# Comparing source keys in the message pass instead of in the attention edge pass

### What is the reference?

```python
# layer 0, attention over the edges (and self loops)
logits  = leaky_relu(a_src[src] + a_dst[dst], 0.2)
e       = exp(logits - segment_max(logits, dst)[dst])
agg     = segment_sum(h[src] * (e / segment_sum(e, dst)[dst])[:, :, None], dst)
# layer 1, message pass
e   = mish(nodes[src] + edges @ W_e_k + W_e_b)
agg = segment_sum(e, dst)
# layer 2: x_i = variables[src]; agg = segment_sum(relu(...), src)
```

### What was edited?

The object `Ranks` for the source keys, with its DMA of the key row and its stage on DVE, is taken out of `attention_edges` and made in `message_edges`, where its counts are used. There it stands two groups behind the indices and one group ahead of `keep`, between `keep` and `hots` in the list of DVE's stages. `keep` now waits for the counts of its group by a semaphore.

```diff
-    def keep(self, dve):
+    def keep(self, dve, ranks):
         def stage(g, q, m):
             done(dve, self.s_pick, g * self.n + self.n - 1)
+            done(dve, ranks.s_rank, g)
...
 # message_edges
-        pl = Places(ph, w, a, t, s, 0, SLOTS, by_act=True)
+        pl, rk = Places(ph, w, a, t, s, 0, SLOTS, by_act=True), Ranks(ph, a, s, 0, SLOTS, s["before"])
...
-            pipelined(sp, [(ph.load(sp, [ph.s_idx, ph.s_goal, ph.s_k]), 0), (second, 0), (pl.load(sp), 0)], GROUPS, 4)
+            pipelined(sp, [(ph.load(sp, [ph.s_idx, ph.s_goal, ph.s_k]), 0), (second, 0), (pl.load(sp), 0), (rk.load(sp), 0)], GROUPS, 4)
...
-            pipelined(dve, [..., (ph.goals(dve), 3), (pl.keep(dve), 3), (pl.hots(dve), 1)], GROUPS, 4)
+            pipelined(dve, [..., (ph.goals(dve), 3), (pl.keep(dve, rk), 3), (rk.ranks(dve), 2), (pl.hots(dve), 1)], GROUPS, 4)
...
 # attention_edges
-        rk = Ranks(ph, a, s, 0, SLOTS, s["before"])
...
-            pipelined(sp, [(ph.load(sp, [ph.s_idx, ph.s_goal, ph.s_k]), 0), (ph.zero(sp, t["sum_dst"], w["zeros"]), 0), (rk.load(sp), 0)], GROUPS, 4)
+            pipelined(sp, [(ph.load(sp, [ph.s_idx, ph.s_goal, ph.s_k]), 0), (ph.zero(sp, t["sum_dst"], w["zeros"]), 0)], GROUPS, 4)
...
             pipelined(dve, [(ph.indices(dve), 0), (exponents, 3), (finish, 5), (logits, 1), (ph.flags(dve, s_d), 2), (maximum, 2), (weighed, 3),
-                            (ph.goals(dve), 3), (scan, 4), (rk.ranks(dve), 1)], GROUPS, 4)
+                            (ph.goals(dve), 3), (scan, 4)], GROUPS, 4)
```

More of the change, by code:

```diff
@@ L1503, in scan @@
                                              ph.sums[:, 1 - b, BLK - 1:BLK], ALU.mult, ALU.add).then_inc(ph.s_scan, 1)
-            pipelined(dve, [(ph.indices(dve), 0), (pl.picks(dve, (0, 1)), 3), (mish, 5), (scan, 5), (numerator, 4), (weigh_argument, 4), (clip, 3), (ph.flags(dve, ph.s_scan), 3), (pl.picks(dve, (2, 3)), 3), (ph.goals(dve), 3), (pl.keep(dve), 3), (pl.hots(dve), 1)], GROUPS, 4)
+            pipelined(dve, [(ph.indices(dve), 0), (pl.picks(dve, (0, 1)), 3), (mish, 5), (scan, 5), (numerator, 4), (weigh_argument, 4), (clip, 3), (ph.flags(dve, ph.s_scan), 3), (pl.picks(dve, (2, 3)), 3), (ph.goals(dve), 3), (pl.keep(dve, rk), 3), (rk.ranks(dve), 2), (pl.hots(dve), 1)], GROUPS, 4)
         @block.scalar
```

### What does the profiler show before the change?

One profiled execution on the slowest core, in us unless ns is written; L12 is line 12 of the kernel. 1 busy time (PEld: TensorE's weight loads), 2 busy tenths in 40 slices (PEclk: granted clock), 3 DMA queues, 4 the chain that ended last, 5 costly groups with the idle time before them and its releaser, 6 DMA issues. The chain is left out here.

```text
span 4405.8 us, 84033 instructions
## 1 busy us (share of the span) xinstructions
PE 2997.1 (68%) x17474; PEld 2329.5 (53%) x17474; DVE 3214.4 (73%) x12307; ACT 2240.0 (51%) x5694; POOL 2943.8 (67%) x2650
## 2 busy tenths in 40 slices
PE   5318886455454559977777769999999677553432
PEld 4217775222222237756555558888888455332321
DVE  7619996777777748876777758888887699765554
ACT  7417775111111116658777746666666444354443
POOL 0354444777777757756777767777777566477777
PEclk9759998555555559989999989999999899855555
DMA  3149998333333328873333234444443799732221
GB/s 29 52 121 312 308 307 252 90 86 93 89 97 91 98 77 283 282 227 75 85 90 91 70 119 154 152 153 153 152 154 130 210 282 288 195 70 67 67 65 57
DMA packets 780735, 635.93 MB, mean 144 GB/s; under 512 B 309152, under 2 KB 589983, under 8 KB 780628
## 3 DMA queue, kind: packets, MB, share of 16 engines
q1 hardware_dynamic: 705364, 499.14, 39.0%
q0 software_dynamic: 75264, 135.68, 11.1%
HBM read 356.51 MB, written 288.47 MB: 146 GB/s over the span
## 5 line engine op out<-in xcount | busy, mean ns | idle before, releaser
L1365 POOL DMA_INDIRECT F_got<-t_att,F_index x392 | 457.3, 1167 | 141.7 <-issue 118.3
L686 POOL DMA_INDIRECT t_by_dst<-A_prec,A_place x196 | 198.2, 1011 | 254.4 <-DVE A_prec L655 222.4
L1209 PE MATMUL C_psO<-k_w,C_r 128*128 128x128 f32 x3136 | 366.2, 275 | 0.0
L1209 PEld LDWEIGHTS C_psO<-k_w,C_r 128*128 128x128 f32 x3136 | 358.1, 192 | 0.0
L1392 POOL DMA_INDIRECT G_got<-t_x,G_index x196 | 239.8, 1224 | 133.8 <-DVE G_index L1275 86.7
L1365 POOL DMA_INDIRECT J_got<-t_x,J_index x196 | 221.7, 1131 | 105.8 <-issue 56.7
L673 POOL DMA_INDIRECT C_prec<-t_ptr,C_pindex x196 | 230.1, 1174 | 81.5 <-issue 53.5
L1374 POOL DMA_INDIRECT t_sum_dst<-F_rows,F_goal x196 | 226.7, 1157 | 66.2 <-issue 57.1
L1365 POOL DMA_INDIRECT F_got<-t_x,F_index x196 | 206.8, 1055 | 92.7 <-issue 49.4
L1408 PE MATMUL J_psK<-k_ident,J_rec 128*128 128x128 f32 x196 | 51.7, 417 | 296.2 <-ACT J_kr L1431 278.5
L2037 PE MATMUL F_psV<-k_ident,F_v 128*8 128x128 f32 x196 | 49.6, 407 | 293.9 <-DVE F_m L1959 254.2
(11 more groups left out here) (330 smaller groups left out, 10914.6 us busy)
## 6 DMA issues: line engine op xcount, KB each, us to landing
t_att<-A_o SPq DMA_DIRECT2D x98, 288.0 KB
t_x<-B_xo SPq DMA_DIRECT2D x98, 260.0 KB, 3.2
C_x<-t_x SPq DMA_DIRECT2D x98, 260.0 KB, 2.6
t_x<-C_xo SPq DMA_DIRECT2D x98, 260.0 KB
t_x<-C_xp SPq DMA_DIRECT2D x98, 260.0 KB, 2.1
G_xd<-t_x SPq DMA_DIRECT2D x98, 260.0 KB, 4.7
A_x<-in_x SPq DMA_DIRECT2D x98, 256.0 KB
t_gat<-A_o SPq DMA_DIRECT2D x98, 256.0 KB
```

The costliest lines, as they stand in the source:

```text
L686: self.nc.gpsimd.indirect_dma_start(self.table, bass.IndirectOffsetOnAxis(ap=self.place[:, m, j:j + 1], axis=0), self.rec[:, m, j, :], Non ...
L1209: last = nc.tensor.matmul(psO[:, j * P:(j + 1) * P], r[:, b, k, j * P:(j + 1) * P], w["w2"][:, k, :], start=(k == 0), stop=(k == 3))
L1365: nc.gpsimd.indirect_dma_start(self.got[k][:, m, j, :], None, x, bass.IndirectOffsetOnAxis(ap=self.index[:, m, k, j:j + 1], axis=0), bound ...
```

### How long did it take before?

| what | value |
|---|---|
| time, median of 3 runs | 4424.22 us (4423.14 to 4429.6) |
| the profiled execution's own time | 4407.59 us |
| span of its trace | 4405.8 us |
| busy share of the span: PE, DVE, ACT, POOL | 68%, 73%, 51%, 67% |
| mean granted TensorE clock | 0.802 of full speed |
| first and last scatter of the attention edge pass | between 800 and 850 us, between 1600 and 1650 us |
| first and last scatter of the message pass | between 2000 and 2050 us, between 2500 and 2600 us |

### What was predicted before the run?

POOL was taken to bound both passes, so moving DVE's comparisons counted 0 us in each; filling and draining, 2 to 4 us added and 2 given back, made +1 us: 4425 us predicted, range 4404 to 4446.

### Faster or slower?

Run time stayed within half a per cent, down by 0.16%.

The changed kernel took 4421.10 us (median of 20 runs), the kernel before 4429.05 us (median of 20 runs beside them): ratio 0.9984, 95% interval 0.9977 to 0.9991. By the ratio that is 7 us faster, with an interval of 4 to 10 us (the medians are 8 us apart). The profiled execution of the kernel before was the fastest of all that this kernel had (4407.59 us), so the spans of the two traces (4405.8 and 4418.1 us) stand in the wrong order; lengths of single passes are compared instead, and only where several traces agree on them.

What follows compares the result with a forecast made beforehand.

Steps and rivals of the forecast that it cites:

- the sum of the prediction: Whole kernel: 0 us from each pass's groups, plus filling and draining, makes +1 us, 4425 us.
- The step that failed: Attention edge pass: removing the comparisons only lengthens DVE's idle time and shortens nothing, 0 us.
- The steps ahead of it: Attention edge pass: POOL is never idle, 17.0 us per group of 12; DVE is idle 4.6 us a group.
- its way to faster: Attention pass: POOL's instructions shorten when DVE does less; 0.3 us a group gives 15 us; chance of over 0.2% faster 0.22.
- the comparisons were to cost nothing: Message pass: DVE's 3.2 us idle a group exceeds the comparisons' 1.93 us, so POOL notices nothing, 0 us.
- its waits for keys and for scatters: Message pass, DVE: the wait for next keys absorbs 1.3 us, the 1.7 us wait for scatters the other 0.6.
- Filling and draining: Pipeline ends, where POOL doesn't set the pace: may add 2 to 4 us in message pass, return 2 in attention.
- The rival for slower: Message pass: one-hots 1.93 us later delay PE, then scatters; 1 us a group adds 49 us; chance of over 0.2% slower 0.22.
- The DMA of the key row: It moves between passes too; DMA engines are busy 0.34 and 0.38 of the time, so counted as nothing.

### Why was the prediction wrong?

Predicted was 1 us slower, with no step of more than 4 us; measured was 7 us faster (ratio 0.9984, interval 0.9977 to 0.9991). The time lay inside the range, but it moved the other way. That it came out so near the time of before was luck: it is what is left of some 29 us won and 24 us lost, and the sum of the prediction had neither.

**The main cause of the gain: the comparisons held up POOL's own instructions.** In the attention edge pass one gather in each group took 1.62 us instead of 1.01, because it started while DVE was in the middle of the comparisons. Without them the pass took 821.6 us instead of 850.9. With the comparisons put back alone, on key rows loaded once, it took 849.0 us; with the DMA of the key row put back alone, 822.7 us. The Trainium skill, "SBUF — State Buffer", section "Who interferes with whom", says that "a DVE instruction with two SBUF inputs contends with a GpSimd instruction that reads SBUF". The traces agree: a comparison reads two tensors from SBUF and the gather its indices, and with four sums over one tensor each at the same place (1.76 us a group, running across the start of a gather) the gather took 1.01 us and the pass 822.6 us. An addition of one tensor in SBUF and one in PSUM didn't hold up gathers either (1.01 us with 0.31 us of it left), where a multiplication of the same size over two SBUF tensors did (1.28 us with 0.40 us left).

**The step that failed** was, of DVE in the attention pass, that "taking the comparisons out lengthens that idle time and shortens nothing: 0 us". The steps ahead of it were right: POOL is never idle in that pass, and DVE has 4.6 us to spare in a group. From these it was taken that the length of POOL's instructions doesn't depend on DVE. It does, and the profile of before had the sign of it: the mean gather took 1167 ns where the median was 1011. With the comparisons gone the mean was 1096 ns, 27.8 us less over the 392 gathers. The prediction named this as its way to faster, with 0.3 us a group; it is 0.6 us.

**In the message pass the comparisons were to cost nothing, and cost 23.7 us** (572.8 to 596.5 us), in two parts.

- About 7 us come with the work. With two wide operations of the same DVE time and hardly any more instructions the pass took 580.1 us, and with the changed kernel's own loop, when it was not fetched anew, 579.2 to 580.5 us in three kernels. That DVE had 3.2 us idle in a group and needed 1.9 was right, and it did take them from its waits for keys and for scatters. In the kernel with 16 instructions ahead of the loop POOL's DMAs of that pass took 437.9 us instead of 433.5, so part of the 7 us is again longer POOL instructions. Filling and draining took part of it too, 54.6 us instead of 53.9 from the first gather to the first scatter and 47.0 instead of 44.1 from the last gather to the last scatter; that is 3.6 us, and the prediction's 2 to 4 us for this were right. What the comparisons' DMA has in it was not measured by itself.
- About 16 us are instruction fetch, of which the prediction had no step. In the changed kernel, at each jump back of DVE's loop, DVE stood still twice, 3.3 and 2.3 us in the mean (22.9/7 and 15.8/7), while 4 of the 5 packets of instructions of that turn came in (the fifth came some 18 us later). With 16 instructions that do no work put ahead of the loop the packets from 2150 to 2500 us fell from 37 to 2, the pass from 596.5 to 580.0 us, and the kernel to a ratio of 0.9939 instead of 0.9984. The length of the body does not do it by itself: a body of 283 instructions without any comparisons left the pass at 572.9 us. The loop was fetched anew in both kernels in which it begins at instruction 1927 of DVE's program, and in none of those in which it begins at 1943, 1979, 2060 or 2090, with bodies of 283 to 285. The Trainium skill, "Runtime: NRT & Kernel Launch", section "Instruction fetch mechanics", says that a taken jump whose target is not in the engine's current window of instructions forces a fetch before the engine can go on; the packets at the jumps agree with it. Why 1927 and not the others stays open: that the body reaches into one more block of instructions there is an argument, needs an offset of the program against the blocks that no run gives, and was not shown.

**The rival for slower** was that the one-hots, coming 1.9 us later, would delay PE and through it the scatters, 49 us. With two wide operations of the same DVE time put at the same place the kernel was 6 us slower; a delay of that size is not there.

**The DMA of the key row** was counted as nothing. For the attention pass that was right: 822.7 us with it, 821.6 us without.

The sum of what was measured: -29 (gathers no longer held up), +7 (work in the message pass), +16 (fetch) make -6 us, beside the 7 us measured.

### What carries over to other kernels?

Before work of a non-limiting engine is called free, compare the mean with the median duration of the limiting engine's instructions, and look at what the other engine does at the start of the long ones: here 2 gathers of 12 took 1.6 us instead of 1.0, and one of them was worth 29 us of the kernel. When a loop body grows, or when anything ahead of it in the same engine's program changes, look at the instruction packets in the steady stretch: 37 instead of 1 with issue waits once in every turn cost 16 us, and 16 instructions without work ahead of the loop removed them, which left the kernel at a ratio of 0.9939. A result near zero can be two larger effects of opposite sign, so lengths of passes are to be compared ahead of totals.

### What did the runs show of the hardware?

- An indirect DMA on POOL that starts while DVE is inside an operation on two SBUF tensors is longer by about the time that is left of that operation, less some 0.1 us. From the timelines: under the widest comparison 0.72 us were left at its start and it took 1.62 us, 0.61 more than 1.01; under an operation over two 128x768 tensors, put into the message pass, 0.59 left and 1.46 us, 0.45 more; under the multiplication of L2005 in the attention pass 0.40 left and 1.28 us, 0.27 more. Under a sum over one SBUF tensor (0.56 left), and under an addition of an SBUF and a PSUM tensor (0.31 left), it took 1.01 us.
- Two tensors are not the only way to it. In the message pass of the kernel before DVE makes one-hots by TENSOR_SCALAR, from one bf16 tensor and a column of keys, one right behind the other: a gather that started at 2317.14 us, with 0.24 us left of one (L453), took 1.13 us, 0.12 more than 1.01.
- What decides when both start at nearly the same moment was not worked out: a gather that started 0.04 us after the first of the 128x768 operations had begun took 1.03 us, and one that started 0.01 us after the widest comparison, right behind the three others, took 1.62.
- Whether a loop of 283 to 285 instructions on DVE is fetched anew in every turn depended on where it begins in the program: 37 and 38 packets in 350 us at instruction 1927, at most 2 at 1943 and three later places. Code in one pass can so change the time of another: comparisons added to the attention pass made the message pass 16 us shorter.
